# Cross-attention with layer norm: a new order of instructions on three engines of a TensorE-bound kernel

### Which function is being tuned?

```python
def _layer_norm(x, gamma, beta):
    mu = jnp.mean(x, axis=-1, keepdims=True)
    var = jnp.mean(jnp.square(x - mu), axis=-1, keepdims=True)
    return (x - mu) * jax.lax.rsqrt(var + LN_EPS) * gamma + beta

# hidden_states 16 x 100 x 512, audio_kv 16 x 361 x 512, 16 heads of 32, all f32, the mask all true
a = _layer_norm(audio_kv, ln_gamma, ln_beta)
Q = (hidden_states @ Wq.T).reshape(B, Tt, HEADS, HEAD_DIM).transpose(0, 2, 1, 3)
K = (a @ Wk.T).reshape(B, Ta, HEADS, HEAD_DIM).transpose(0, 2, 1, 3)
V = (a @ Wv.T).reshape(B, Ta, HEADS, HEAD_DIM).transpose(0, 2, 1, 3)
scores = jnp.einsum('bhtd,bhsd->bhts', Q, K) * scale
scores = jnp.where(mask, scores, jnp.float32(-jnp.inf))
attn = jax.nn.softmax(scores, axis=-1)
out = jnp.einsum('bhts,bhsd->bhtd', attn, V)
out = out.transpose(0, 2, 1, 3).reshape(B, Tt, D)
return hidden_states + jnp.tanh(gate) * (out @ Wo.T)
```

### What does the change do?

The instructions are the same; their order is new on TensorE, ScalarE and VectorE. On TensorE the sums of the batch before stand behind the first value projection, the second scores and two key projections follow, and the transpose of the deviations stands behind those; the first output projection of a quad waits for each group's low split ahead of that group, and no longer for all four ahead of the first. On ScalarE the copies of the context, the value evictions, the exponentials and the statistics are put at other places, by two lists (batches 0 to 3, and later ones). On VectorE the last key eviction stands ahead of a quad's low splits and those ahead of the last `shift`, and `keep_nT_lo`, `scale_attn`, `add_chunks` and `column_maximum` are at other places.

```diff
--- before.py
+++ after.py
@@ -595,10 +595,11 @@
                 return slice(m * P, (m + 1) * P)
 
             def out_projection(u):
-                pe.wait_ge(attn_lo, G * (u // DC + 1))
 
                 pe.wait_ge(k_kept, G * (u + QB + 1) + G - 1 if u < PIECES - 1 else G * B)
                 for g in range(G):
+                    if u % DC == 0:
+                        pe.wait_ge(attn_lo, G * (u // DC) + g + 1)
                     last = split_product(piece_bank(u)[:, 0:QCOLS], woh[:, g, out_columns(u % DC)],
                                          wol[:, g, out_columns(u % DC)], attnTh[:, g], attnTl[:, g],
                                          g == 0, g == G - 1)
@@ -636,10 +637,13 @@
             for b in range(LAST - 1):
                 n = b + 1
                 scores(b, 0)
+                v_projection(n, 0)
                 if b >= 1:
 
                     probability_sums(b - 1)
-                v_projection(n, 0)
+                scores(b, 1)
+                k_projection(n, 0)
+                k_projection(n, 1)
                 for i, (_, _, at) in enumerate(NORM_GROUPS):
                     if i >= 1 and at == b - 1:
 
@@ -648,9 +652,6 @@
                         else:
                             pe.wait_ge(std_kept, 1)
                         std_transpose(i, ps_av)
-                scores(b, 1)
-                k_projection(n, 0)
-                k_projection(n, 1)
                 scores(b, 2)
                 v_projection(n, 1)
                 scores(b, 3)
@@ -866,29 +867,26 @@
                 n = b + 1
                 if b < QB:
                     taken = [s for s in range(B) if STATS_STEP[s] == b]
+                    keep_nT_hi(b + 2, 0)
                     keep_scores(b, 0)
-                    keep_nT_hi(b + 2, 0)
                     if b >= 1:
                         keep_attn(b - 1)
+                    keep_scores(b, 1)
+                    keep_nT_hi(b + 2, 1)
                     keep_v(n, 0)
-                    keep_scores(b, 1)
+                    for s in taken[:-1]:
+                        key_means(s)
+                    keep_scores(b, 2)
                     for i, (_, _, at) in enumerate(NORM_GROUPS):
                         if i >= 1 and at == b - 1:
                             keep_std(i, ps_av)
                     exponentials(b, 0)
-                    for s in taken[:-1]:
-                        key_means(s)
-                    keep_scores(b, 2)
-                    keep_nT_hi(b + 2, 1)
+                    keep_v(n, 1)
+                    keep_scores(b, 3)
                     exponentials(b, 1)
-                    keep_scores(b, 3)
-                    keep_v(n, 1)
+                    exponentials(b, 2)
                     for s in taken[:-1]:
                         key_variances(s)
-                    if b % QB == 0 and b >= QB:
-                        for g in range(G):
-                            split_attn_hi(b // QB - 1, g)
-                    exponentials(b, 2)
                     for s in taken[-1:]:
                         key_means(s)
                     exponentials(b, 3)
@@ -898,30 +896,29 @@
                 else:
                     taken = [s for s in range(B) if STATS_STEP[s] == b]
                     keep_scores(b, 0)
-                    if b >= 1:
-                        keep_attn(b - 1)
-                    keep_nT_hi(b + 2, 0)
                     keep_v(n, 0)
+                    keep_attn(b - 1)
                     keep_scores(b, 1)
-                    exponentials(b, 0)
                     for s in taken[:-1]:
                         key_means(s)
-                    keep_nT_hi(b + 2, 1)
+                    exponentials(b, 0)
+                    keep_nT_hi(b + 2, 0)
                     keep_scores(b, 2)
                     for i, (_, _, at) in enumerate(NORM_GROUPS):
                         if i >= 1 and at == b - 1:
                             keep_std(i, ps_av)
-                    exponentials(b, 1)
+                    keep_v(n, 1)
+                    keep_scores(b, 3)
                     for s in taken[:-1]:
                         key_variances(s)
-                    keep_v(n, 1)
-                    keep_scores(b, 3)
+                    exponentials(b, 1)
                     if b % QB == 0 and b >= QB:
                         for g in range(G):
                             split_attn_hi(b // QB - 1, g)
-                    exponentials(b, 2)
                     for s in taken[-1:]:
                         key_means(s)
+                    exponentials(b, 2)
+                    keep_nT_hi(b + 2, 1)
                     exponentials(b, 3)
                     keep_v(n, 2)
                     for s in taken[-1:]:
@@ -1273,31 +1270,26 @@
                     column_maximum(b, 0)
                     if b >= 1:
                         invert_sums(b - 1)
+                    column_maximum(b, 1)
+                    shift(b, 0)
+                    keep_k(n, 0)
                     keep_nT_lo(b + 2, 0)
-                    shift(b, 0)
-                    column_maximum(b, 1)
-                    keep_k(n, 0)
-                    keep_k(n, 1)
                     shift(b, 1)
+                    column_maximum(b, 2)
                     if b >= 1:
                         scale_attn(b - 1)
-                    column_maximum(b, 2)
+                    keep_k(n, 1)
                     add_chunks(b, 0)
                     column_maximum(b, 3)
                     shift(b, 2)
+                    keep_k(n, 2)
                     add_chunks(b, 1)
-                    if b % QB == 0 and b >= QB:
-                        for g in range(G):
-                            split_attn_lo(b // QB - 1, g)
-                    keep_k(n, 2)
                     shift(b, 3)
                     keep_k(n, 3)
+                    keep_nT_lo(b + 2, 1)
                     add_chunks(b, 2)
                     if b < LAST - 2:
                         add_chunks(b, 3)
-                    keep_nT_lo(b + 2, 1)
-                    if b >= QB:
-                        finish_out(b - QB)
                     for i, (_, _, at) in enumerate(NORM_GROUPS):
                         if i >= 1 and at == b:
                             norm_guess(i)
@@ -1308,35 +1300,35 @@
                     column_maximum(b, 0)
                     if b >= 1:
                         invert_sums(b - 1)
-                    keep_nT_lo(b + 2, 0)
                     shift(b, 0)
                     column_maximum(b, 1)
                     keep_k(n, 0)
+                    keep_nT_lo(b + 2, 0)
                     keep_k(n, 1)
                     shift(b, 1)
+                    add_chunks(b, 0)
+                    column_maximum(b, 2)
                     if b >= 1:
                         scale_attn(b - 1)
-                    column_maximum(b, 2)
-                    add_chunks(b, 0)
                     column_maximum(b, 3)
                     shift(b, 2)
-                    if b % QB == 0 and b >= QB:
-                        for g in range(G):
-                            split_attn_lo(b // QB - 1, g)
                     keep_k(n, 2)
-                    shift(b, 3)
-                    add_chunks(b, 1)
                     keep_k(n, 3)
                     for i, (_, _, at) in enumerate(NORM_GROUPS):
                         if i >= 1 and at == b:
                             norm_guess(i)
+                    if b % QB == 0 and b >= QB:
+                        for g in range(G):
+                            split_attn_lo(b // QB - 1, g)
+                    shift(b, 3)
+                    keep_nT_lo(b + 2, 1)
+                    add_chunks(b, 1)
                     add_chunks(b, 2)
-                    keep_nT_lo(b + 2, 1)
-                    if b < LAST - 2:
-                        add_chunks(b, 3)
                     for i, (_, _, at) in enumerate(NORM_GROUPS):
                         if i >= 1 and at == b:
                             norm_finish(i)
+                    if b < LAST - 2:
+                        add_chunks(b, 3)
                     if b >= QB:
                         finish_out(b - QB)
```

### What does the profiler show before the change?

The page is one execution under the profiler, slowest core; times in us unless marked ns, Lnnn a source line. Parts: engine busy times, 40 slices in busy tenths (PEclk is TensorE's granted clock), DMA queues, the critical chain, the costliest instruction groups (busy, mean ns, idle before and its releaser), DMA issues.

```text
span 467.3 us, 13022 instructions
## 1 busy us (share of the span) xinstructions
PE 458.4 (98%) x5487; PEld 395.1 (85%) x5487; DVE 385.7 (83%) x646; ACT 332.5 (71%) x573; POOL 114.0 (24%) x71
## 2 busy tenths in 40 slices
PE   9999999999999999999999999999999999999997
PEld 9889888787878787888888887888888878889886
DVE  6487988988898889888878989878888799789882
ACT  4563669969796988778877887777375676658750
POOL 0000024141413231322323141223223231425600
PEclk9999999999999999999999999999999999999999
DMA  7977351423233231505042321212040304201101
GB/s 245 324 240 250 125 175 16 150 67 102 67 98 88 84 102 35 168 3 184 17 139 64 121 84 55 84 51 88 5 120 16 110 32 125 52 20 42 38 3 70
DMA packets 31906, 45.12 MB, mean 97 GB/s; under 512 B 5768, under 2 KB 24024, under 8 KB 31848
## 3 DMA queue, kind: packets, MB, share of 16 engines
q1 hardware_dynamic: 31848, 44.29, 30.5%
HBM read 40.24 MB, written 4.02 MB: 95 GB/s over the span
## 4 chain that ended last, share of the span: by engine, by line
PE 64%; DVE 18%; ACT 8%; DMA 4%; issue 2%; SPq 2%; POOL 1%; DVEq 0%; ACTq 0%; POOLq 0%
PE ps_w L374 16%; PE ps_w L375 14%; PE ps_w L376 14%; PE ps_s L519 8%; PE ps_av L539 4%; DVE probs L1163 4%; ACT probs L764 2%; DVE maxima L1154 2%; PE ps_av L552 2%; DVE attn_split L1197 2%; DVE maxima L1158 2%; ACT probs L771 2%; DMA recip_scratch<-recips 1%; DVE prob_sums L1174 1%; DVE prob_sums L1171 1%
## 5 line engine op out<-in xcount | busy, mean ns | idle before, releaser
L976 POOL PARTITION_ALL_REDUCE maxima<-maxima x64 | 112.9, 1764 | 310.4 <-DVE maxima L1158 310.4
L764 ACT ACTIVATE probs<-ps_s,key_all 128x400 f32<-128x400 f32 x180 | 110.3, 682 | 39.5 <-PE ps_s L519 38.0
L771 ACT ACTIVATE probs<-probs 128x1200 f32<-128x1200 f32 x60 | 72.5, 1208 | 36.4 <-DVE probs L1163 36.3
L1163 DVE TENSOR_TENSOR probs<-probs,maxima 128x1200 f32<-128x1200 f32 x60 | 84.1, 1402 | 10.7 <-POOL maxima L976 10.7
L519 PEld LDWEIGHTS ps_s<-q_sb,kT 32*128 32x128 f32 (+1 forms) x1536 | 46.2, 179 | 17.0 <-issue 15.7
L519 PE MATMUL ps_s<-q_sb,kT 32*128 32x100 f32 (+1 forms) x1536 | 56.9, 277 | 0.0
L1154 DVE TENSOR_TENSOR maxima<-probs 128x400 f32<-128x400 f32 x60 | 34.7, 579 | 17.9 <-ACT probs L764 17.4
L1148 DVE SCALAR_TENSOR_TENSOR kT<-std_bc,kv_bias,ps_w 128x361 f32<-128x361 f32 x60 | 35.2, 587 | 10.8 <-PE ps_w L376 10.8
L374 PE MATMUL ps_w<-wqh,wkh 128*128 128x362 f32 x128 | 43.2, 338 | 0.0
L376 PE MATMUL ps_w<-wqh,wkl 128*128 128x362 f32 x128 | 42.4, 332 | 0.0
L375 PE MATMUL ps_w<-wql,wkh 128*128 128x362 f32 x128 | 42.0, 328 | 0.0
(11 more groups left out here) (176 smaller groups left out, 952.9 us busy)
## 6 DMA issues: line engine op xcount, KB each, us to landing
cT<-in_ctxT SPq DMA_DIRECT2D x32, 361.0 KB, 3.6
ctx_sb<-in_ctx SPq DMA_DIRECT2D x16, 512.0 KB, 4.0
ctx_sb<-in_ctx SPq DMA_DIRECT2D x16, 210.0 KB, 4.6
std_bc<-std_scratch SPq DMA_DIRECT2D x16, 180.5 KB, 3.3
recip_bc<-recip_scratch SPq DMA_DIRECT2D x56, 50.0 KB, 1.9
v_all<-in_xT SPq DMA_DIRECT2D x3, 800.0 KB, 7.4
x_all<-in_xT SPq DMA_DIRECT2D x12, 200.0 KB, 3.2
out_columns_dram<-x_all SPq DMA_DIRECT2D x12, 200.0 KB, 2.6
```

Source lines behind the costliest of these rows:

```text
L764: nc.scalar.activation(probs_of(b)[:, g, c].rearrange("p (j t) -> p j t", j=HG), ps_s[:, :, c * T:(c + 1) * T], ACT.Identity, bias=key_all ...
L771: nc.scalar.activation(probs_of(b)[:, g], probs_of(b)[:, g], ACT.Exp, scale=scale).then_inc(probs_ready, 1)
L976: nc.gpsimd.partition_all_reduce(rowmax[:, g % 2], colmax[:, g % 2], P, bass.bass_isa.ReduceOp.max).then_inc(rowmax_ready, 1)
L1163: nc.vector.tensor_tensor(probs_of(b)[:, g], probs_of(b)[:, g], rowmax[:, g % 2:g % 2 + 1].to_broadcast([P, SC, GT]), ALU.subtract).then_i ...
```

### What were the times without the change?

| | |
|---|---|
| time, median of 3 runs | 468.99 us (468.82 to 469.32) |
| profiled execution: time, span | 469.14 us, 467.3 us |
| granted TensorE clock, whole span | 1.00 of full speed |
| busy: TensorE (PE), its weight loads (PEld) | 458.4 us (98%), 395.1 us (85%) |
| busy: VectorE (DVE), ScalarE (ACT) | 385.7 us (83%), 332.5 us (71%) |
| busy: GpSimd (POOL) | 114.0 us (24%) |
| chain that ended last, by engine | PE 64%, DVE 18%, ACT 8%, DMA 4% |

### What was expected?

The prediction took TensorE to bound the kernel, so that only its waits could change. Its terms, -2.4 + 1.6 + 0.4 = -0.4 us, gave 468.6 us, range 467.2 to 470.2.

### Faster or slower?

New time over old: 0.995, so faster.

| | before | after |
|---|---|---|
| time, median (lowest to highest), 5 runs each | 468.99 us (468.46 to 469.44) | 466.89 us (465.87 to 467.60) |
| ratio, with its 95% interval | | 0.995 (0.9938 to 0.9962) |
| profiled execution: time, span | 469.14, 467.3 us | 466.89, 465.1 us |
| first scores of batch 0 start at | 61.00 us | 62.06 us |
| from there to the first scores of batch 14 | 351.97 us | 348.50 us |

A forecast was written before the change was run, and what follows sets the result against it.

The forecast's parts named there:

- the forecast of -0.4 us: Whole kernel: waits that go, -2.4 us, later last exponentials in batch 0, +1.6, and small costs, +0.4.
- the step that failed: Batch loop, batches 1 to 3: waits for the last exponentials stay, as the same work stands between scores and exponentials.
- TensorE bounds the kernel, and only its waits can move: Whole kernel: TensorE is busy 458.4 of 467.3 us and keeps the same products, so only its waits go or grow.
- The 1.5 us that TensorE waits, in all, ahead of the first output projections of batches 4, 8 and 12: Each quad's first output projection: with late splits behind the keys and a wait per group, 1.5 us goes.
- The 0.5 us ahead of two transposes: Transposes of deviations: moved behind two key projections, they no longer meet the copy they wait for; 0.5 us goes.
- the allowance of 0.4 us for idle that is not counted: TensorE, around the waits that go: idle is a little longer than counted, so 0.4 us more goes.
- In batch 0 variances and means both stand ahead of the last exponentials: 1.6 us: ScalarE, batch 0: variances now follow the exponentials of group 2, so the last exponentials come 1.6 us later.
- Another 0.4 us for the copy of the context and for tight last groups in batches 4 and 8: Context copy ahead of first scores in batches 1 to 3 may cost 0.2 us, tight last groups another 0.2.
- The slower side, 470.4 us: Batches 1 to 8: later sums and attention copy, earlier splits; each waits 0.2 to 0.3 us more for last exponentials.

### Why the prediction missed: waits that were held to stay

The main cause of the outcome: between the first scores of batch 0 and those of batch 14 the changed kernel takes 3.47 us less, and that is 2.18 us in batches 4, 8 and 12 (output projections no longer wait behind four late splits), 0.83 us in front of two transposes, and 1.69 us of waits for the last exponentials of batches 1 to 3, against 1.15 us more in batch 0. In the profiled execution the opening of the kernel took 1.06 us of it back and the end 0.21, which leaves 2.2 us; the medians differ by 2.1 (ratio 0.995, 0.9938 to 0.9962). So the batches beat the forecast of -0.4 us by 3.07 us, of which 1.69 are the step that failed, and the time lay closer to the forecast than the batches only by luck: the opening, for which nothing was forecast, came out slower.

- *TensorE bounds the kernel, and only its waits can move.* Right: it is busy 458.1 us of 465.1 after the change, with a wait for last exponentials left only in batch 0, 1.88 us long.
- *The 1.5 us that TensorE waits, in all, ahead of the first output projections of batches 4, 8 and 12 goes, since VectorE's key evictions now stand ahead of the late splits.* Right in its mechanism. With only the key evictions put ahead of the splits, and a wait per group, in the kernel before, the time fell from 469.75 to 467.70 us, and the three batches by 2.21 us.
- *The 0.5 us ahead of two transposes, in batches 1 and 3, goes.* It went, and was 0.83 us. These two terms, with the allowance of 0.4 us for idle that is not counted, were put at 2.4 us and measured 3.01. The allowance was too small: a wait costs what its row shows and about 0.2 us beside it. The ends of the matmuls behind which it stands are recorded later than the next could start (a 512-column product is recorded as 0.39 us long, and the next starts 0.23 us after it), and that overlap is lost too.
- *In batch 0 variances and means both stand ahead of the last exponentials: 1.6 us.* Right in its mechanism: with the variances put back ahead of the exponentials of group 2, batch 0 fell from 24.67 to 23.58 us, and the kernel ran at 0.990 of the time before in place of 0.995 (more than the 1.09 us of batch 0 accounts for). The size was 1.15 us, as the exponentials of group 2 came about 0.4 us earlier than the forecast took them: from the last scores it is 4.86 us to them, where it had been 5.81.
- *Batches 1 to 3 keep their waits for the last exponentials, since the same work stands between scores and exponentials.* This is the step that failed: it put at nothing a term that measured -1.69 us. The same operations did stand there, but on VectorE they did not last as long. Before, the add of the exponentials stood right behind the third shift (the subtraction of the maximum ahead of the exponentials), beside GpSimd's reduction over the partitions, and took 1.22 us; with a key eviction in that place the eviction takes 0.58 and the add behind it 0.72, and the fourth shift comes 0.5 us earlier. With only these two swapped back in the changed kernel, the three batches were 1.07 us longer. The other 0.62 us came with VectorE's fourth maximum, which started 2.48, 2.25 and 2.69 us behind the last scores before and 2.25 in all three after. Before, the scaling of the attention, ahead of the third maximum, waited for its reciprocals, which come back through DRAM: 0.59 us in batch 1, nothing in batch 2, 0.64 in batch 3. After, it stands behind that maximum and waits for nothing. An add beside a reduction lasted 1.11 us there in all three batches, in batch 2 too, where the fourth maximum was in time; and in a profile of the kernel with only the quads' part changed, batch 3 had no wait for reciprocals, the fourth maximum started at 2.25 us, and the batch took 24.24 us in place of 24.66. So this part goes by the wait for the reciprocals; a run that moves only the scaling was not made. The third key eviction put ahead of its add, and the second behind the third maximum, with nothing else changed in the kernel before, took only 0.63 us off the three batches, since there the fourth maximum stayed late (2.42 to 2.84 us) and ScalarE's means kept the last exponentials 3.19 us behind those of group 2.
- *Another 0.4 us for the copy of the context and for tight last groups in batches 4 and 8.* It did not come: no wait stands there after, and in batch 4 the last exponentials start 0.23 us later from the last scores, within what the output projection gives.
- *The slower side, 470.4 us: sums about 3 us later make batches 1 to 8 wait for exponentials.* Not so: of these waits none is left in batches 1 to 8. But TensorE's order is not free: alone in the kernel before it cost 3.5 us (ratio 1.0084). The first value projection, without the sums of 0.8 us ahead of it, then waits up to 0.74 us for the low part of the next context, in five batches, and the waits for the third key eviction grew by 1.0 us. The change moves `keep_nT_lo` and the key evictions on VectorE as well, and in it neither wait shows. The forecast had put no price on TensorE's order, and needed none for the whole, but no part of this order can be judged by itself.

What stays open is the opening. It has the same instructions in the same order, and the batches began 1.06 us later in the changed kernel's profile. In the trace the delay is there within the first 7.5 us: the third group of query products starts at 6.15 us before and at 7.47 after, 1.32 us later, and at the first scores 1.06 of it is left. That is why the time moved less than the batches; why the products of those microseconds ran slower is not known.

### What carries over to other kernels?

When operations change places on VectorE, do not carry their old durations with them: look at what GpSimd does at the new place, and put an operation that reads PSUM, not one with two SBUF inputs, beside a GpSimd reduction. Put an operation that waits for a transfer behind the one that the next engine awaits: here a scaling ahead of a maximum handed its wait of 0.6 us on. Count a wait of TensorE by the distance between two landmarks in a batch with it and in one without, as the idle in its row is some 0.2 us short. And where an engine's list has a statistic ahead of an operation that is awaited, an earlier input gains nothing until the statistic moves too.

### What did the hardware show that was not expected?

The same code of the opening ran at two speeds. TensorE's timeline, the first four query products before, and then after:

```profile
4.61 0.98 PE L416 MATMUL ps_s<-nTh,wqh 128*128 128x400 f32 x4
5.43 0.88 PE L419 MATMUL ps_s<-nTh,wql 128*128 128x400 f32 x4
```

```profile
4.90 1.68 PE L416 MATMUL ps_s<-nTh,wqh 128*128 128x400 f32 x4
6.38 1.25 PE L419 MATMUL ps_s<-nTh,wql 128*128 128x400 f32 x4
```

Four products of 400 columns took 1.48 us from start to start after, 0.37 each, and 0.82 us before, though the granted clock stands at 1.00 of full speed in both for every microsecond of that stretch, and TensorE had run its short warm-up products without a pause from 1.04 us on. In the profiles of the changed kernel and the three built from it this group took 1.39 to 1.48 us, in those of the kernel before and the three built from it 0.81 to 0.82. So clean a division speaks for the code, though what in it stays open. The times do not settle it: of the changed kernel with the variances put back, the profiled execution took 465.60 us, the other three 464.39 to 464.66, as if these had not had the slow start. No profile shows one of them.

VectorE's 11.4 us of busy time that went are mostly adds that no longer meet a reduction. The second add of a group (`prob_sums<-prob_sums,probs`) took 718 ns on average before and 584 after, 7.5 us in all: before, one of them stood beside a reduction in each of the 14 batches of the loop and took 1.11 us; after, none did. In batches 5 to 7, 9 to 11 and 13, where TensorE waited for no exponentials, that gained nothing. The lower splits of a quad, four operations with two SBUF inputs, took 2.86 us together in batch 4 before and 2.27 after, at their new place.

GpSimd's reduction pays too: in the batch loop of the kernel before it is recorded as 1.47 to 1.52 us where no shift runs beside it (only the first took longer), and as 2.35 to 2.36 wherever a shift, 1.40 us with two SBUF inputs, began 0.38 us ahead of it.
